# A residual added by accumulating DMAs within SBUF in place of VectorE

### Which function is being tuned?

```python
def _gn(v, G=32, eps=1e-5):
    B_, C_, H_, W_ = v.shape
    g = v.reshape(B_, G, C_ // G, H_, W_)
    m = jnp.mean(g, axis=(2, 3, 4), keepdims=True)
    s = jnp.var(g, axis=(2, 3, 4), keepdims=True)
    return ((g - m) / jnp.sqrt(s + eps)).reshape(v.shape)

def conv(x, weight, bias_p):
    xs = sparsify_input(x)      # keeps the 2 largest of each 4 channels
    ws = sparsify_weight(weight)
    out = jax.lax.conv_general_dilated(xs, ws, window_strides=(1, 1), padding=((1, 1), (1, 1)),
                                       dimension_numbers=('NCHW', 'OIHW', 'NCHW'))
    return out + bias_p[None, :, None, None]

x = x + conv(_gn(x), weight, bias_p)
```

### What does the change do?

VectorE's addition over a whole chunk is gone. GpSimd, after each half has been evicted, issues a DMA from that half of stage to the same half of xs with an add as its accumulating operation; when both have landed it issues the store. A half of stage is given back to ScalarE when its own DMA has landed.

```diff
--- before.py
+++ after.py
@@ -206,6 +206,8 @@
         both_kept = sem("both_kept")
         quad_done = sem("quad_done")
         set_free = sem("set_free")
+        staged = sem("staged")
+        added = [sem("added0"), sem("added1")]
         stage_free = sem("stage_free")
 
 
@@ -355,9 +357,19 @@
             pool.wait_ge(mask_moved, 48)
             second_image(5, 6)
 
+            pool.sem_inc(stage_free, QUADS)
+
             def slot(i, b, p, s, t):
-
-                pool.wait_ge(stage_free, t + 2)
+                for q in range(QUADS):
+                    pool.wait_ge(set_free, QUADS * t + q + 1 + SETS)
+                    pool.sem_inc(staged, 1)
+                    half = slice(s * CPIX + q * QROWS * W, s * CPIX + (q + 1) * QROWS * W)
+                    pool.dma_start(xs[:, p, half],
+                                   stage[:, q * QROWS:(q + 1) * QROWS, :].rearrange("p h w -> p (h w)"),
+                                   accum_op=ALU.add).then_inc(added[q], 16)
+                for q in range(QUADS):
+                    pool.wait_ge(added[q], 16 * (t + 1))
+                    pool.sem_inc(stage_free, 1)
                 pool.dma_start(out_chan[b, :, pix(s)], xs[:, p, pix(s)]).then_inc(stored[p][s], 16)
                 if exists(t + 2 * CHUNKS):
 
@@ -411,8 +423,7 @@
             def evacuate(t, p, s, q):
 
                 act.wait_ge(quad_done, QUADS * t + q + 1)
-                if q == 0:
-                    act.wait_ge(stage_free, t + 1)
+                act.wait_ge(stage_free, QUADS * t + q + 1)
                 dst = stage[:, q * QROWS:(q + 1) * QROWS, :].rearrange("p (r e) w -> p e r w", e=2)
                 src = banks[:, bank_set(p, s, q), :, 0:TPIX].rearrange("p e (r w) -> p e r w", w=W)
                 nc.scalar.activation(dst, src, ACT.Identity, bias=bias_s[:, 0:1],
@@ -609,14 +620,6 @@
                 V.tensor_tensor(v16[:, ring, 2], d2, d1, ALU.subtract)
                 V.tensor_tensor(v16[:, ring, 3], d3, d1, ALU.subtract).then_inc(v_done, 1)
 
-            def residual(t, k, p):
-
-                dve.wait_ge(set_free, QUADS * (t + 1) + SETS)
-                V.tensor_tensor(xs[:, p, pix(k)], xs[:, p, pix(k)], stage[:, :, :].rearrange("p h w -> p (h w)"),
-                                ALU.add).then_inc(stage_free, 1)
-
-            dve.sem_inc(stage_free, 1)
-
             steps = [0]
 
             def step(ins, wait=True):
@@ -718,7 +721,6 @@
                     channel_stats()
                 if s == 1 and exists(t + 2 * CHUNKS):
                     keep_shift(i + 1, p)
-                residual(t, s, p)
 
             slots(dve, slot)
```

### Where does the old version spend its time?

How to read it: one execution, slowest core, us unless ns; L and a number is a source line. 1 busy time by engine, 2 the same in 40 slices (tenths; PEclk the granted TensorE clock), 3 DMA queues, 4 the chain that set the end, 5 groups by cost and what they waited for, 6 DMA issues and landing times.

```text
span 2017.2 us, 27523 instructions
## 1 busy us (share of the span) xinstructions
PE 1894.1 (94%) x9979; PEld 971.5 (48%) x9979; DVE 1833.6 (91%) x1772; ACT 1207.9 (60%) x1348; POOL 136.2 (7%) x247
## 2 busy tenths in 40 slices
PE   0599999999999999999999999999999999999998
PEld 0244544555445545444545454445544555455554
DVE  7999998999999999999999999899999999999992
ACT  4656666666666656656666665666656666664442
POOL 4000000000000000000000000000000000000000
PEclk9799999999999999999999999999999999999999
DMA  8466666666566666666665665656666566654431
GB/s 255 144 182 186 190 192 177 190 192 187 183 186 184 190 182 187 185 181 192 191 191 182 187 191 180 191 178 192 180 185 193 185 192 185 188 177 129 139 114 73
DMA packets 173030, 362.39 MB, mean 180 GB/s; under 512 B 72032, under 2 KB 144096, under 8 KB 172896
## 3 DMA queue, kind: packets, MB, share of 16 engines
q1 hardware_dynamic: 140640, 155.00, 31.8%
q0 software_dynamic: 32256, 205.54, 27.4%
HBM read 232.03 MB, written 128.45 MB: 179 GB/s over the span
## 4 chain that ended last, share of the span: by engine, by line
DVE 38%; DMA 21%; issue 17%; SPq 11%; ACT 8%; PE 4%; DVEq 0%; POOL 0%; POOLq 0%; ACTq 0%
DMA xb<-x 21%; DVE mask_b L583 11%; SPq L261 10%; ACT xb L385 8%; DVE tmp L567 6%; DVE tmp L568 5%; DVE tmp L578 3%; PE banks L744 3%; DVE tmp L572 3%; DVE x L598 2%; SPq L266 1%; DVE tmp L570 1%; DVE v L608 1%; DVE v L609 1%; DVE v L610 1%
## 5 line engine op out<-in xcount | busy, mean ns | idle before, releaser
L744 PE MATMUL banks<-x,w_hi 128*128 128x444 f16 (+3 forms) x4032 | 835.1, 352 | 0.0
L744 PE MATMUL banks<-v,w_sum 128*128 128x444 f16 (+1 forms) x2688 | 583.3, 353 | 21.7 <-DVE v L610 19.3
L744 PEld LDWEIGHTS banks<-x,w_hi 128*128 128x128 f16 x4032 | 395.7, 98 | 368.2 <-issue 3.7
L385 ACT ACTIVATE xb<-xb,params 128x1792 f32<-128x1792 f32 x110 | 196.8, 1789 | 510.7 <-DMA xb<-x 505.3
L744 PEld LDWEIGHTS banks<-v,w_sum 128*128 128x128 f16 x2688 | 263.0, 99 | 264.3 <-issue 25.4
L429 ACT ACTIVATE junk<-xs,shift 128x1792 f16<-128x1792 f32 x214 | 379.7, 1774 | 7.2 <-DMA xs<-x 6.6
L744 PE MATMUL banks<-v,w_lo 128*128 128x444 f16 (+1 forms) x1344 | 328.5, 353 | 44.5 <-ACT m L408 43.1
L393 ACT ACTIVATE x<-z,params 128x1792 f16<-128x1792 f32 x112 | 200.4, 1790 | 215.8 <-DVE z L592 215.8
L744 PE MATMUL banks<-v,w_hi 128*128 128x444 f16 (+1 forms) x1344 | 328.3, 353 | 0.0
L418 ACT ACTIVATE stage<-banks,bias_s,w_pow 128x896 f32<-128x896 f32 x224 | 241.8, 1080 | 34.6 <-PE banks L800 27.5
L615 DVE TENSOR_TENSOR xs<-xs,stage 128x1792 f32<-128x1792 f32 x112 | 226.1, 2019 | 23.4 <-ACT stage L418 23.4
(11 more groups left out here) (84 smaller groups left out, 1027.5 us busy)
## 6 DMA issues: line engine op xcount, KB each, us to landing
xs<-x POOLq DMA_DIRECT2D x112, 896.0 KB, 4.8
out<-xs POOLq DMA_DIRECT2D x112, 896.0 KB, 3.8
xb<-x SPq DMA_DIRECT2D x440, 224.0 KB, 4.0
mask_dram<-mask_b SPq DMA_DIRECT2D x112, 224.0 KB, 2.1
mask_c<-mask_dram SPq DMA_DIRECT2D x112, 224.0 KB, 4.2
stage<-x SPq DMA_DIRECT2D x4, 224.0 KB, 7.3
xs<-x SPq DMA_DIRECT2D x4, 224.0 KB, 7.8
v<-weight SPq DMA_DIRECT2D x1, 576.0 KB, 3.6
```

What stands on the lines that cost most here:

```text
L385: nc.scalar.activation(blk, blk, ACT.Abs, bias=params[:, p, 1:2], scale=1.0).then_inc(abs_done, 1)
L744: return nc.tensor.matmul(dst[:, :, u:v], w, src[:, :, u + dx:v + dx], start=start, stop=stop, skip_group_check=True)
```

### What were the times without the change?

| | before |
|---|---|
| time, median of 3 | 2027.51 us |
| the profiled execution: its own span | 2017.2 us |
| PE busy | 1894.1 us (94%) |
| DVE busy | 1833.6 us (91%) |
| ACT busy | 1207.9 us (60%) |
| POOL busy | 136.2 us (7%) |
| residual, L615 on DVE, 112 times | 226.1 us, 2019 ns each |
| DMA engines busy, 100 to 1700 us | 0.62 |
| PE waits for ACT m (L408), 200 to 1800 us | 37.7 us in 43 waits |
| PE waits for issue, same stretch | 2.4 us |

### Did it help?

The kernel now needs 13.3% more time.

The changed kernel takes 2295.55 us (2293.76 to 2300.21, 4 runs) beside 2027.7 us for the kernel before on the same chip: a ratio of 1.133, 95% interval 1.1312 to 1.1347, or 268 us more. The prediction was 2180 us, between 2045 and 2320 us, so the time lies inside the range and 116 us above the forecast.

A forecast was written before the change was run, and what follows sets the result against it. The prediction took the loop through the xb load, 17.12 us a chunk, as the bound. To 2027.5 us it added 150 us (1.4 us over about 108 chunks) and 2 us for the end: about 2180 us, range 2045 to 2320.

The forecast's parts named there:

- The bound: Loop from mask store through xb load, absolute value, compare and threshold to next mask: 17.12 us a chunk, residual outside it.
- "No gain" from VectorE's relief: On VectorE beside the loop: removing 2.02 us of work a chunk gains nothing, only longer idle time before the compare.
- The engine time of an addition: On the 16 DMA engines: 1.25 us per 448 KB half if adding were free, perhaps double with the destination read.
- 1.4 us a chunk, from the second half alone: In the xb load: the second half's DMA moves data meanwhile, so xb lands 1.25 to 2.5 us later, taken as 1.4.
- The addition at the end: At the kernel's end: a DMA of some 4 us replaces a 2.02 us VectorE addition, adding 2 us.

### Why the direction was right and the size was too small

The main cause of the 268 us is this: the accumulating DMAs take time of the 16 DMA engines while xb loads, and the kernel's turn runs through that load. The loop is mask store, xb load, ScalarE's absolute value, VectorE's compare and threshold, mask again. Its turn, the time from one chunk's mask to the next one's, grew from 17.30 to 19.93 us. From a mask's store until xb has landed, about 10 us in the changed kernel, GpSimd's queue took 49.5% of the engines' time. The prediction had this cause and this direction, and 2295.55 us lies inside its 2045 to 2320 us; but it counted 150 us for what cost 268 us. Three measured parts account for it as ratios to the kernel before. With the addition left out altogether and the store kept behind the xb load, the kernel took 2003.28 us, 0.9915 of before: that is what VectorE's relief is worth. With the first half's DMA put back into that kernel it took 2111.58 us, a ratio of 1.0452, so this half costs 5.4% of the kernel before. With the second half's DMA alone, where the store also comes after xb, it took 2187.51 us, a ratio of 1.0804, so that half costs 8.9%. 0.9915 + 0.0537 + 0.0889 = 1.134, and both together measured 1.133. That the parts add so closely is partly luck, since each kernel has its own phases.

- **The bound.** The prediction put the loop through the xb load at 17.12 us a chunk, with the residual outside it. That held for most chunks; the next point has the exception. From the kernel without addition and with the store held to the changed one, the turn grows by 2.76 us and the chain's wait for xb by 2.7 us, which leaves nothing for the rest of the loop. GpSimd's own chain is not the bound: it waits for ScalarE's eviction before its additions, 449 us of 200 to 1800 us.
- **"No gain" from VectorE's relief.** Nearly right, but not quite. The kernel without the addition and with the store held is 0.85% faster than before (interval 0.7 to 1.0%), 17 us. The chain of the kernel before, 575 to 640 us, shows where a part of that comes from:
```profile
599.96 0.63 DVE tmp L578
600.61 1.36 DVE mask_b L583
...
602.55 2.08 DVE x L598
...
606.33 1.08 DVE v L608
...
609.58 0.50 DVE first_part L492
...
610.21 0.07 DVE xs L615
612.15 1.08 DVE tmp L567
```
  In a chunk with an image's statistics VectorE has more to do, so xb is ready first and the residual stands on the chain between mask and compare. The compare waited for ScalarE in 79 of 93 chunks and not in the others. Between 200 and 1800 us the 13 turns of this kind took 17.78 us before and 17.27 us without the addition and with the store held, the 13 turns behind them 18.34 and 18.06 us, and all others 17.01 and 16.97 us. So about half of the gain is in the turns of this kind. The prediction read one chunk, at 1000 to 1020 us, and took it for all. Much more was not to be had: that kernel's turn is 17.17 us, and TensorE's own work is 16.7 us a chunk.
- **The engine time of an addition.** The prediction gave a half 1.25 us as a copy and up to double that with the destination read. The queue's share gives 2.62 us, just above that bound, and 1.62 us when the same bytes were only copied. With the copies the kernel took 2216.6 us, a ratio of 1.0947, so about 78 us of the loss belong to the addition itself and the rest to moving the bytes there at all.
- **The step that failed: 1.4 us a chunk, from the second half alone.** The prediction let only the second half meet the xb load. The first half does as well. Its DMA stands in GpSimd's queue behind the load of xs; in one turn it was issued at 1010.79 us, with a median landing of 7.1 us, so it runs into the mask's store (1014.39 us) and the xb load after it. By the packets it had not begun by then, if the queue keeps its order: from 1010 to 1014.4 us GpSimd's queue had moved 114 packets of the 144 that the load of xs has, and in the 10 us after it 318, where one half's addition has 144. With the store held behind xb, the first half's DMA cost 108 us, 1.0 us a chunk. That load of xs stands so late because it waits for the store, and the store for the second half's DMA. The second half alone was mis-sized too: 8.9% of 2027.7 us over 112 chunks is 1.6 us, against the 1.4 us. The two come to 2.6 us a chunk, some 288 us, where 1.4 us and 150 us were counted. Less the 17 us of VectorE's relief that is about 271 us, and 268 us were measured.
- **What the prediction did not ask.** VectorE's addition also kept the store waiting until xb had landed. With no addition by anyone the store went out 3 us behind the mask and the kernel took 2160.04 us, 6.65% slower than before; a wait that put it behind xb again gave 2003.28 us, 0.85% faster than before. In the changed kernel the second half's DMA has that effect: in one turn the store is issued at 1005.39 us, after ScalarE had xb at 1004.78 us, so this cost does not appear in it.
- **The addition at the end.** The last DMA wait on the chain that ended last is 4.20 us where VectorE took 2.04 us. About 2 us, as forecast, and nothing beside 268.

The Trainium skill says in DMA: Bandwidth & Descriptors, section "Issuing engines are not separate DMA queues", that transfers issued from different engines run on the same 16 DMA engines and interleave. The trace agrees: from a mask's store until xb has landed, GpSimd's queue has 49.5% and SyncE's 48.2% of the engines' time. The same page, section "Queues, rings and completion order", says that an engine goes round its queues packet by packet. By that rule a transfer of SyncE gets no precedence for being on the critical loop, and the landings of a quarter of xb, 5.2 us in place of 4.0 us, agree.

Not every microsecond of the additions was paid for. They take 5.24 us of engine time a chunk and lengthen the turn by 2.76 us over the kernel without them and with the store held. Most of the rest fell where the engines had been idle: by their busy shares, 0.63 of 17.17 us and 0.77 of 19.93 us, their idle time went from about 6.4 to 4.6 us a turn. Whether another order of GpSimd's transfers would hide more was not tried.

### What carries over to other kernels?

Before work moves from an engine to the DMA engines, find the transfer on the critical loop and lay the new one beside it in time: what counts is not the mean DMA share (0.62 here) but the share while that transfer runs. Look also at what the removed instruction held back: here it kept a store of 896 KB out of a critical load, and taking it away alone cost 6.65%, while one wait in its place left a kernel 0.85% faster than before. (Both leave the residual out, so they show what the order of the transfers costs and are no replacement.) Read several turns of the loop, with the rare one among them, before a piece of work is called off the path.

### What did the runs show of the hardware?

- An accumulating DMA of 448 KB within SBUF takes 2.62 us of all 16 engines in this kernel by the queue's added busy time, the plain copy 1.62 us. It shows 144 packets and not 80, while the bytes are counted alike. GpSimd's issue of it takes 874 ns and that of the plain copy 542 ns. The Trainium skill lists the addition in DMA: Bandwidth & Descriptors, section "SDMA does more than copy", as a unit in the data stream that reduces two streams; the extra packets agree with a second stream that is read, which is an inference and not measured.
- The granted TensorE clock fell from 1.00 to 0.96 over 200 to 1800 us, when TensorE's waits for ScalarE's m rose from 37.7 to 183.0 us, and its busy time rose from 1894.1 to 1973.3 us for the same instructions. In the kernel without addition and with the store held, whose waits are 26.0 us, the clock of the stretch is 1.00 again. The lower clock went with the longer waits in these runs. It is not the loss: TensorE's matmuls hold 0.4% of the changed kernel's chain of waits from 200 to 1800 us.
